# Router weights, high and low parts side by side: four products for the logits of a block instead of six

**Profiler page.** The page is one execution under the profiler, slowest core; times in us unless marked ns, Lnnn a source line. Parts: engine busy times, 40 slices in busy tenths (PEclk is TensorE's granted clock), DMA queues, the critical chain, the costliest instruction groups (busy, mean ns, idle before and its releaser), DMA issues.

```text
span 937.5 us, 18000 instructions
## 1 busy us (share of the span) xinstructions
PE 910.2 (97%) x6118; PEld 685.5 (73%) x6118; DVE 696.1 (74%) x1704; ACT 531.8 (57%) x794; POOL 511.3 (55%) x537
## 2 busy tenths in 40 slices
PE   7999999999999999999999999989999999999997
PEld 6878887777778856666666666558788877777786
DVE  6998787554444889989998999988887875544435
ACT  6666743132233478878887888876667431322322
POOL 6343305555652588887888788934432045655530
PEclk9999999999999999999999999999999999999999
DMA  8143228777774510010001002004432187777725
GB/s 260 49 137 107 74 86 214 178 178 182 181 191 92 179 46 24 23 42 26 23 23 45 22 12 79 24 12 131 142 99 73 56 232 173 183 178 183 173 38 178
DMA packets 95512, 101.89 MB, mean 109 GB/s; under 512 B 18768, under 2 KB 86736, under 8 KB 95440
## 3 DMA queue, kind: packets, MB, share of 16 engines
q1 hardware_dynamic: 83152, 83.17, 28.7%
q0 software_dynamic: 12288, 17.83, 11.2%
HBM read 65.44 MB, written 35.54 MB: 108 GB/s over the span
## 4 chain that ended last, share of the span: by engine, by line
PE 67%; DVE 18%; issue 6%; ACT 5%; POOL 3%; DMA 0%; DVEq 0%; POOLq 0%; SPq 0%; ACTq 0%
PE zT L1048 8%; PE gu L1068 7%; PE gu L90 7%; PE gu L92 6%; PE gu L91 6%; PE pj_at L90 3%; PE down L90 3%; PE down L92 3%; PE down L91 3%; PE pv_at L1766 3%; PE pj_at L92 3%; PE pj_at L91 3%; PE zT L1057 2%; PE scores_at L1750 2%; DVE turned_at L2008 2%
## 5 line engine op out<-in xcount | busy, mean ns | idle before, releaser
L90 PE MATMUL gu<-x_hi,gu_hi 128*128 128x512 f32 x264 | 120.7, 457 | 0.8 <-DVE act_gu L1351 0.7
L820 POOL DMA_INDIRECT rows<-z_rows,slots x64 | 69.0, 1078 | 67.7 <-DVE slots L1342 49.1
L1868 ACT ACTIVATE capped_at<-scores_at 128x2048 f32<-128x2048 f32 x64 | 93.1, 1455 | 20.5 <-PE scores_at L1750 20.2
L92 PE MATMUL gu<-x_lo,gu_hi 128*128 128x512 f32 x264 | 103.9, 394 | 0.0
L91 PE MATMUL gu<-x_hi,gu_lo 128*128 128x512 f32 x264 | 103.6, 392 | 0.0
L1128 ACT CAST a_hi<-act_gu 128x512 fp32r<-128x512 f32 x96 | 59.2, 617 | 75.9 <-DVE act_gu L1351 63.1
L1876 ACT ACTIVATE probs_at<-capped_at 128x2048 f32<-128x2048 f32 x64 | 95.1, 1486 | 2.5
L90 PE MATMUL down<-down_hi,a_hi 128*128 128x256 f32 x300 | 93.9, 313 | 0.6 <-DVE a_lo L1361 0.4
L1230 ACT ACTIVATE y<-gu,rows 128x256 f32<-128x256 f32 x64 | 30.3, 474 | 109.7 <-PE gu L1068 94.6
L1945 POOL TENSOR_SCALAR_AFFINE_SELECT probs_at<-probs_at 128x1024 f32<-128x1024 f32 x64 | 85.6, 1342 | 9.6 <-ACT probs_at L1876 8.9
L1048 PE MATMUL zT<-w_gu,xT 128*128 128x352 f32 x256 | 86.3, 460 | 0.0
(11 more groups left out here) (262 smaller groups left out, 2602.5 us busy)
## 6 DMA issues: line engine op xcount, KB each, us to landing
w_gu<-in_w_gate SPq DMA_DIRECT2D x64, 176.0 KB, 2.6
w_gu<-in_w_up SPq DMA_DIRECT2D x64, 176.0 KB, 3.2
w_down<-in_w_down SPq DMA_DIRECT2D x64, 176.0 KB
z_rows<-z SPq DMA_DIRECT2D x16, 512.0 KB, 3.8
acc<-base SPq DMA_DIRECT2D x10, 512.0 KB, 3.2
out<-base SPq DMA_DIRECT2D x10, 512.0 KB, 3.2
xn_at<-acc SPq DMA_DIRECT2D x16, 256.0 KB, 2.7
x<-xn_at SPq DMA_DIRECT2D x16, 256.0 KB, 2.1
```

What stands on the lines that cost most here:

```text
L90: nc.tensor.matmul(out, w_hi, x_hi, start=first, stop=False)
L92: return nc.tensor.matmul(out, w_hi, x_lo, start=False, stop=last)
L820: pool.indirect_dma_start(out=gathered_rows[:, n, :], out_offset=None, in_=m.z_rows, in_offset=bass.IndirectOffsetOnAxis(ap=slots[:, e:e + ...
L1868: nc.scalar.activation(capped[:, u % 2, :, 0:n], scores[:, :, 0:n], ACT.Tanh, scale=QK_SCALE / SOFTCAP).then_inc(capped_ready, 1)
```

**Starting point.**

| what | value |
|---|---|
| median of 3 runs | 943.64 us (939.25 to 944.14) |
| the profiled execution, its span | 937.5 us |
| TensorE (PE) busy | 910.2 us, 97% |
| VectorE (DVE) busy | 696.1 us, 74% |
| ScalarE (ACT) busy | 531.8 us, 57% |
| TensorE, VectorE busy from 20 to 55 us | 32.81 and 32.25 of 35 us |
| TensorE, VectorE busy from 55 to 90 us | 34.15 and 30.94 of 35 us |
| TensorE, VectorE busy from 90 to 120 us | 30.00 and 23.66 of 30 us |
| TensorE, VectorE busy from 640 to 680 us | 39.19 and 35.23 of 40 us |
| TensorE, VectorE busy from 680 to 715 us | 34.88 and 28.48 of 35 us |
| granted TensorE clock from 0 to 760 us | 1.00 of 2.4 GHz |

**Task.**

```python
x = L0_attn_X                                       # (16, 256, 256): 4096 tokens of 256
x = x + 0.5 * _L0_ffn_ref(_layernorm(x), ...)       # mixture of experts
x = x + _L0_attn_ref(_layernorm(x), ...)            # attention, 16 heads
x = x + 0.5 * _L0_ffn_ref(_layernorm(x), ...)       # mixture of experts again, same weights

def _L0_ffn_ref(inp, w_norm, w_router, w_gate, w_up, w_down, sw_gate, sw_up, sw_down, w_shared_gate):
    x = w_norm * (inp * rsqrt(mean(inp * inp) + EPS))
    logits = x @ w_router                           # 32 experts
    probs = softmax(logits)
    w_topk, sel = top_k(probs, 4)
    ...                                             # tokens gathered by expert, 128 at most for each
    y = einsum('ecf,efh->ech', silu(g) * u, w_down) # every expert; added back with its weight
    ...
    sh = silu(x @ sw_gate) * (x @ sw_up) @ sw_down  # shared expert
    sh = sigmoid(x @ w_shared_gate) * sh
    return inp + out + sh
```

**Change tried.** The router's weight tile holds the high part in columns 0 to 33 and the low part in columns 34 to 67; there is one tile instead of two. A matmul with the high part of the tokens gives both high by high and low by high, in separate rows of the result; a second one with the low part of the tokens gives high by low and also low by low, which was not computed before. ScalarE copies 68 rows instead of 34, each of the four transposes has 68 columns instead of 34, and VectorE copies the second sum of the transposed logits to SBUF and adds the first sum (in PSUM) to it before it looks for the best experts.

```diff
@@ -42,6 +42,7 @@
 LAST = FS - 5 * P
 GU = 2 * MT - 1
 RW = E + 2
+RW2 = 2 * RW
 PAD = P
 UNDERFLOW = -104.0
 SOFTCAP = 50.0
@@ -365,7 +366,7 @@
 
     def on_scalar(act):
         act.wait_ge(loaded, (3 + KC) * 16)
-        act.copy(m.router_hi[:], raw_router).then_inc(hi_made, 1)
+        act.copy(m.router[:], raw_router).then_inc(hi_made, 1)
 
     def on_vector(dve):
         dve.wait_ge(made, 5)
@@ -383,7 +384,8 @@
             last = dve.bn_stats(front.stats[:, j, :], front.blocks[0][:, j, :])
         front.variances(dve, 0, last)
         dve.wait_ge(hi_made, 1)
-        dve.tensor_tensor(m.router_lo[:], raw_router, m.router_hi[:].bitcast(F32), ALU.subtract).then_inc(router_made, 1)
+        dve.tensor_tensor(m.router[:, :, RW:RW2], raw_router[:, :, 0:RW], m.router[:, :, 0:RW].bitcast(F32),
+                          ALU.subtract).then_inc(router_made, 1)
 
     def on_tensor(pe, spare):
         pe.wait_ge(constants, 1)
@@ -493,6 +495,7 @@
         warm = sb("warm", [P, 1], F32)
         logitsT = sb("logitsT", [P, BLK], F32)
         row_max = sb("row_max", [P, TJ], F32)
+        logits = sb("logits", [P, TJ, RW], F32)
         d = sb("d", [P, TJ, E], F32)
         top = sb("top", [P, TJ, 8], F32)
         top_at = sb("top_at", [P, TJ, 8], U32)
@@ -520,8 +523,8 @@
 
         zT = [psum(f"zT{k}", [P, BLK]) for k in range(KC)]
         small = psum("small", [P, BLK])
-        logits = small[:, 0:TJ * RW].rearrange("p (j e) -> p j e", e=RW)
-        upto = small[:, 256:256 + P]
+        parts = small[:, 0:TJ * RW2].rearrange("p (j n e) -> p j n e", n=2, e=RW)
+        upto = small[:, 288:288 + P]
         starts = small[:, 0:E8]
         gu = [psum(f"gu{n}", [P, BLK]) for n in range(3)]
         down = [psum(f"down{n}", [P, 2, C]) for n in range(2)]
@@ -632,16 +635,13 @@
 
         def first_router():
 
+            bank = down[0][:].rearrange("p j c -> p (j c)")
             for k in range(KC):
                 reached(pe, hi_ready, k + 1)
-                nc.tensor.matmul(down[0][:].rearrange("p j c -> p (j c)"), m.router_hi[:, k, :], x_hi[0][:, k, :],
-                                 start=k == 0, stop=False)
-                nc.tensor.matmul(down[0][:].rearrange("p j c -> p (j c)"), m.router_lo[:, k, :], x_hi[0][:, k, :],
-                                 start=False, stop=False)
+                nc.tensor.matmul(bank, m.router[:, k, :], x_hi[0][:, k, :], start=k == 0, stop=False)
             for k in range(KC):
                 reached(pe, lo_ready, k + 1)
-                last = nc.tensor.matmul(down[0][:].rearrange("p j c -> p (j c)"), m.router_hi[:, k, :], x_lo[0][:, k, :],
-                                        start=False, stop=k == KC - 1)
+                last = nc.tensor.matmul(bank, m.router[:, k, :], x_lo[0][:, k, :], start=False, stop=k == KC - 1)
             last.then_inc(lT_ready, 1)
 
         def router(r):
@@ -649,8 +649,8 @@
             h = held(r)
             for k in range(KC):
                 reached(pe, lo_ready, KC * r + k + 1)
-                last = split_matmul(nc, zT[0][:], m.router_hi[:, k, :], m.router_lo[:, k, :], x_hi[h][:, k, :],
-                                    x_lo[h][:, k, :], k == 0, k == KC - 1)
+                nc.tensor.matmul(zT[0][:], m.router[:, k, :], x_hi[h][:, k, :], start=k == 0, stop=False)
+                last = nc.tensor.matmul(zT[0][:], m.router[:, k, :], x_lo[h][:, k, :], start=False, stop=k == KC - 1)
             last.then_inc(lT_ready, 1)
 
         def make_z(r, pieces=range(TJ)):
@@ -873,7 +873,8 @@
                 reached(pe, lT_taken, r + 1)
                 at_least(pe, counted, r)
                 for j in range(TJ):
-                    last = nc.tensor.transpose(logits[:, j, :], logitsT[0:RW, j * P:(j + 1) * P], m.ident[0:RW, 0:RW])
+                    last = nc.tensor.transpose(parts[:, j].rearrange("p n e -> p (n e)"),
+                                               logitsT[0:RW2, j * P:(j + 1) * P], m.ident[0:RW2, 0:RW2])
                 last.then_inc(logits_ready, 1)
 
             def count(r):
@@ -1101,7 +1102,7 @@
                 reached(act, lT_ready, r + 1)
                 at_least(act, logits_ready, r)
                 bank = zT[0][:] if before or r > 0 else down[0][:].rearrange("p j c -> p (j c)")
-                nc.scalar.copy(logitsT[0:RW, :], bank[0:RW, :]).then_inc(lT_taken, 1)
+                nc.scalar.copy(logitsT[0:RW2, :], bank[0:RW2, :]).then_inc(lT_taken, 1)
 
             def exponentials(r):
                 reached(act, top_ready, r + 1)
@@ -1271,6 +1272,8 @@
                 reached(dve, logits_ready, r + 1)
                 at_least(dve, exps_ready, 2 * r)
 
+                step(dve.tensor_copy(logits[:], parts[:, :, 1, :]))
+                step(dve.tensor_tensor(logits[:], parts[:, :, 0, :], logits[:], ALU.add))
                 dve.tensor_scalar(gate_in[:], logits[:, :, E], -88.0, None, ALU.max)
                 step(dve.reduce_max(row_max[:], logits[:, :, 0:E], AX.X))
                 step(dve.tensor_tensor(d[:], logits[:, :, 0:E], row_max[:].unsqueeze(2).to_broadcast([P, TJ, E]),
@@ -2286,8 +2289,7 @@
         m.gu_lo = sb("gu_lo", [P, KC, GU, P], F32R)
         m.down_hi = sb("down_hi", [P, MT, C], F32R)
         m.down_lo = sb("down_lo", [P, MT, C], F32R)
-        m.router_hi = sb("router_hi", [P, KC, P], F32R)
-        m.router_lo = sb("router_lo", [P, KC, P], F32R)
+        m.router = sb("router", [P, KC, P], F32R)
         m.qk_hi = sb("qk_hi", [P, KC, 6, P], F32R)
         m.qk_lo = sb("qk_lo", [P, KC, 6, P], F32R)
         m.v_hi = sb("v_hi", [P, KC, C], F32R)
```

**Estimate beforehand.** TensorE was taken to limit the whole kernel, with TensorE and VectorE taking turns where the router works. On the path, -3.7 us and +3.1 us summed to about -0.5 us: 943.2 us, range 939.5 to 947.8.

**After the run.** Change in run time: +0.76%.

The changed kernel takes 947.67 us (median of 4 runs, 944.48 to 950.64) where the kernel before takes 941.44 us (939.08 to 944.14). The ratio is 1.0076, with a 95% interval of 1.0048 to 1.0104: slower, by about 7 us. The profiled execution has a span of 942.5 us (937.5 before).

A forecast was written before the change was run, and what follows sets the result against it.

The forecast's parts named there:

- What the two operations take: VectorE's added copy out of PSUM and add, each with a wait: about 0.62 us a block, 10 us in all.
- later reads from SBUF save nothing: VectorE's reads of the logits from SBUF instead of PSUM, behind the add, save next to nothing.
- ScalarE's copy of 68 rows: ScalarE's copy of 68 rows should take as long as that of 34, being as wide.
- In how many blocks they lie on the path: Choice of the experts (top_experts) lies on the chain in five blocks, 0.62 us each: +3.1 us.
- What TensorE saves: Router: two fewer matmuls save about 0.47 us a block, wider transposes give back 0.08 us; net 0.39 us.
- What that saving is worth: Router products or transposes lie on the chain in about nine or ten blocks, 0.39 us each: -3.7 us.
- The way to the other side: VectorE, over 85% busy in the first blocks, falls behind; TensorE stalls in most blocks: about 950 us; slower had 0.17.

**Why the prediction was wrong.**

The measured outcome was slower by 0.76% (ratio 1.0076, interval 1.0048 to 1.0104), 947.67 us. The forecast was no change that can be told, 943.2 us, within 939.5 to 947.8 us. The direction was missed. The time lies inside the range, 0.1 us below its upper end, and that is luck: the forecast took 943.64 us, a median of three runs, for the kernel before, and a fourth run brought that median to 941.44 us. From 943.64 us the measured ratio would have led to 950.8 us.

**The main cause.** VectorE, which works its operations in one fixed order, sets the pace in most of the routing stretch, also in blocks where the kernel before shows TensorE as busy without a break. The copy and the add are 0.66 us more in each of 16 blocks, 10.6 us in all, and cost about 1.0% of the time, 9.6 us by the ratios and 7.6 us by the spans of the profiled executions: without them the changed kernel's ratio is 0.9974, with them 1.0076, with them twice 1.0171. Put into the kernel before, with its six products, they give 1.0091 by themselves. Placed elsewhere in VectorE's order, behind the choice of the experts, two operations of nearly that size still give 1.0063, in a kernel that without them has 0.9974.

**Step by step.**

- *What the two operations take* was right: 0.62 us a block forecast, 0.66 us measured, 10.1 us more busy time of VectorE in all. That later reads from SBUF save nothing was right too (`row_max` 280 ns before, 279 ns after), and so was that ScalarE's copy of 68 rows takes as long as that of 34 (median 577 ns in both kernels).
- *In how many blocks they lie on the path* is the step that failed. The prediction counted the blocks in which the chain of the kernel before (followed back from the last instruction, at each step to what released it) runs through the choice of the experts, five, and charged 0.62 us in those alone, 3.1 us. The runs show 7.6 to 9.6 us. After the change the chain runs through the add in 11 blocks. A chain shows one path and says nothing of how near the next one is. Some of that could have been read in the kernel before, as the distance from the end of `chosen` to the start of the count that uses it. VectorE's timeline and TensorE's, kernel before, at a place that was not on the chain through VectorE:

```profile
733.58 0.69 DVE L1288 TENSOR_TENSOR chosen<-iota_e,top_f 128x512 bf16<-128x512 f32 x1
```

```profile
734.73 0.40 PE L882 MATMUL small<-upto,chosen 128*128 128x128 bf16 x4
```

`chosen` ends at 734.27 us and the count starts at 734.73 us: 0.46 us of slack, less than the added 0.66 us even if TensorE gains nothing. The same distance is 0.5 us or less in 8 of the 16 blocks. The changed kernel at that place:

```profile
739.36 0.40 PE L883 MATMUL small<-upto,chosen 128*128 128x128 bf16 x4 [0.93 <-DVE chosen L1291]
```

- *That distance alone would have misled too.* In each of the 8 blocks the added 0.66 us is longer than this distance; the excess comes to 3.1 us over all 8, no more than the forecast had. It leaves out two things. The first is what VectorE makes behind `chosen`. In the fourth block of the kernel before the count starts 2.13 us after `chosen` ends, but TensorE already waits, ahead of the count, for `act_gu`, the next result in VectorE's order, and in the changed kernel it waits longer. Before, then after:

```profile
65.57 0.50 PE L90 MATMUL gu<-x_hi,gu_hi 128*128 128x512 f32 x1 [0.69 <-DVE act_gu L1351]
```

```profile
68.08 0.50 PE L91 MATMUL gu<-x_hi,gu_hi 128*128 128x512 f32 x1 [1.81 <-DVE act_gu L1354]
```

The second thing left out is that VectorE carries a delay on to the next block. Against the changed kernel without the two operations, the count starts 1.07 us later in the second block, 2.58 us in the fourth, 3.40 us in the fifth, 3.41 us in the seventh, 4.19 us in the eighth, and 7.64 us in the last of the second feed-forward. The delay grows in ten blocks and by no more than 0.1 us in the other six, and in the blocks where it grows it often grows by more than one block's 0.66 us.
- *What TensorE saves* was held to be 0.39 us a block. It is more: where nothing waits, the router's products from the first start to the last take 0.74 us (109.09 to 109.83 us) instead of 1.16 us (105.81 to 106.97 us), and the wider transposes are cheaper, not dearer, by 0.28 us (below). That is about 0.7 us a block, some 11 us in all, as an estimate from these two places. For the transposes the forecast took 0.36 us from the first of the four narrow ones to the next product and let it grow to 0.44 us with the width; in the changed kernel that distance is 0.21 us.
- *What that saving is worth* was put at 3.7 us, in nine or ten blocks. Measured, with the two operations left out, it is 0.26% of the time, about 2.4 us, with 0.5 to 4.3 us by the interval, so the forecast's size can't be called wrong. It came about by two errors that partly cancel: the saving was mis-sized downwards, and it was credited in blocks where VectorE held TensorE up all the same. With the saving and without the two operations the counts of the second to the fifth block start at most 0.07 us earlier than in the kernel before; only from the sixth block on does it show, up to 3.01 us at the last count.
- *The way to the other side* named the mechanism rightly: VectorE falls behind, and TensorE, which waited little, stands still in most blocks, with about 950 us. This is what happened, somewhat weaker, in 8 waits for `chosen` of 7.3 us together, and it was given the smaller chance, 0.17 for slower.

Measured each by itself, the two sides nearly add up: -0.0026 for TensorE's, with the two operations left out, and +0.0091 for VectorE's, with the two operations put into the kernel before, give 1.0065, inside the interval of 1.0048 to 1.0104.

**How the profile misled.** Over the whole execution TensorE is busy 97% and VectorE 74%, and in the stretch from 55 to 90 us TensorE is busy 34.15 of 35 us. A matmul's recorded duration (0.39 us) is longer than the distance to the next (0.23 us), so a short wait need not show in the busy time. The Trainium skill, "Perfetto Trace Analysis", section "Optimization Strategy", says that a kernel can have several regimes and that the most contended engine can change over time. The runs here bear this out for the routing stretch alone: an added pair of VectorE operations, 10.6 us in all, cost 1.0%, and TensorE's saving of about the same length gave 0.26%, although TensorE's busy share is the higher one in that stretch too. No run here changed the attention's work.

**What to carry to other kernels.**

Where two engines work in lockstep, a chain that runs through one of them is no proof that the other has room: for each place where work is added, measure the distance from the end of the result to the start of its user, for that result and for those behind it in the engine's order, and carry what is not absorbed on to the next block. To trade work of TensorE for work of VectorE did not pay here, although VectorE was busy only 30.94 of 35 us from 55 to 90 us; shares, of the whole kernel or of a stretch, don't tell. Leaving the added work out and doubling it gives the slope and shows quickly which engine sets the pace.

**What the hardware showed that was not expected.**

Four transposes of 68 x 128 are cheaper for TensorE than four of 34 x 128. From the last product ahead of them to the second one behind them it takes 0.76 us (80.98 to 81.74 us) in the changed kernel and 1.04 us (78.65 to 79.69 us) in the one before; 13 of the 16 blocks of the changed kernel have 0.76 or 0.77 us, and 12 of the kernel before 1.02 to 1.04 us. The kernel before with VectorE's two operations put in has 1.03 us, the changed kernel without them 0.76 us, so it goes with the wider transposes and not with VectorE. The weight loads show where it is. The kernel before:

```profile
78.43 0.19 PEld L92 LDWEIGHTS gu<-x_lo,gu_hi 128*128 128x128 f32 x1
78.97 0.32 PEld L876 LDWEIGHTS small<-ident,logitsT 34*128 34x128 f32 x4 [0.36 <-issue]
79.34 0.19 PEld L90 LDWEIGHTS gu<-x_hi,gu_hi 128*128 128x128 f32 x1
```

The changed kernel:

```profile
80.75 0.19 PEld L93 LDWEIGHTS gu<-x_lo,gu_hi 128*128 128x128 f32 x1
80.98 0.49 PEld L876 LDWEIGHTS small<-ident,logitsT 68*128 68x128 f32 x4
81.39 0.19 PEld L91 LDWEIGHTS gu<-x_hi,gu_hi 128*128 128x128 f32 x1
```

The first load of 34 rows starts 0.54 us after the load ahead of it, with 0.36 us in which it waited for nothing that the profile shows; the first load of 68 rows starts 0.23 us after, at the same time as the product ahead of it. No run here shows why the load of 34 rows comes so late.
